# Last-stage products placed one slot later than their transposes, and one interleaved sequence for the end of the kernel

**Trace summary.** One profiled execution on the slowest core, in us unless ns is written; L12 is line 12 of the kernel. 1 busy time (PEld: TensorE's weight loads), 2 busy tenths in 40 slices (PEclk: granted clock), 3 DMA queues, 4 the chain that ended last, 5 costly groups with the idle time before them and its releaser, 6 DMA issues.

```text
span 764.4 us, 33976 instructions
## 1 busy us (share of the span) xinstructions
PE 702.8 (92%) x15594; PEld 582.4 (76%) x15594; DVE 551.6 (72%) x1039; ACT 279.1 (37%) x503; POOL 103.1 (13%) x191
## 2 busy tenths in 40 slices
PE   8799998989999999888879999997999999999965
PEld 7687886767777777676869898976887888877854
DVE  6799757868788777776764363448996777887764
ACT  4533342434535434353753342435442211121121
POOL 3210121111020110200001010102110101211121
PEclk9899999999999999999989999999999999999998
DMA  8334000010101001100220030005300000000001
GB/s 293 110 116 121 3 6 3 7 58 4 59 4 59 4 16 47 59 5 4 97 98 1 1 124 1 1 6 169 119 12 3 3 3 3 3 16 17 15 15 56
DMA packets 16654, 33.32 MB, mean 44 GB/s; under 512 B 2048, under 2 KB 2176, under 8 KB 16512
## 3 DMA queue, kind: packets, MB, share of 16 engines
q1 hardware_dynamic: 15856, 29.95, 11.5%
q0 software_dynamic: 512, 1.05, 0.7%
q10 hardware_dynamic: 144, 0.15, 0.1%
HBM read 29.05 MB, written 2.10 MB: 41 GB/s over the span
## 4 chain that ended last, share of the span: by engine, by line
PE 72%; DVE 14%; issue 9%; ACT 3%; POOL 2%; DMA 0%; DVEq 0%; ACTq 0%; POOLq 0%
PE ps L1255 15%; PE ps L1121 11%; PE ps L1462 10%; PE ps L1125 10%; PE ps L1123 10%; PE ps L1495 6%; PE ps L1155 3%; PE ps L1276 2%; PE ps L1245 2%; DVE stats L767 2%; PE ps L1317 1%; DVE row_max L788 1%; DVE sc L786 1%; DVE den L933 1%; PE ps L1286 1%
## 5 line engine op out<-in xcount | busy, mean ns | idle before, releaser
L1121 PE MATMUL ps<-wt,a_hi 128*128 128x512 f32 x252 | 105.5, 418 | 0.3 <-issue 0.2
L1125 PE MATMUL ps<-wt,a_lo 128*128 128x512 f32 x252 | 100.5, 399 | 0.0
L1123 PE MATMUL ps<-wt,a_hi 128*128 128x512 f32 x252 | 100.0, 397 | 0.0
L1255 PEld LDWEIGHTS ps<-solve 32*32 32x32 f32 x5120 | 71.0, 105 | 29.5 <-issue 21.2
L1255 PE MATMUL ps<-solve 32*32 32x64 f32 (+1 forms) x5120 | 79.9, 212 | 13.9 <-issue 8.3
L443 POOL TENSOR_SCALAR norm<-mean_var 128x1 f32<-128x1 f32 x48 | 13.9, 289 | 576.9 <-DVE mean_var L768 576.3
L1462 PE MATMUL ps<-a_hi,wt 128*128 128x256 f32 x320 | 76.3, 280 | 1.6 <-issue 1.2
L1462 PE MATMUL ps<-a_lo,wt 128*128 128x256 f32 x320 | 76.0, 279 | 0.0
L532 ACT ACTIVATE ex<-sc 128x512 f32<-128x512 f32 x32 | 20.2, 632 | 149.0 <-DVE sc L789 148.9
L1462 PEld LDWEIGHTS ps<-a_hi,wt 128*128 128x128 f32 x320 | 60.0, 188 | 2.1 <-issue 1.3
L512 ACT ACTIVATE xn<-xres,norm 128x512 f32<-128x512 f32 x48 | 38.9, 812 | 62.0 <-POOL norm L449 61.9
(11 more groups left out here) (133 smaller groups left out, 1441.8 us busy)
## 6 DMA issues: line engine op xcount, KB each, us to landing
raw<-gate_w SPq DMA_DIRECT2D x3, 1024.0 KB, 5.2
raw<-up_w SPq DMA_DIRECT2D x3, 1024.0 KB, 5.4
raw<-down_w SPq DMA_DIRECT2D x3, 1024.0 KB, 5.5
raw<-a_wqkv SPq DMA_DIRECT2D x3, 1024.0 KB, 5.2
raw<-x_wo SPq DMA_DIRECT2D x2, 1024.0 KB, 6.5
raw<-a_wo SPq DMA_DIRECT2D x2, 1024.0 KB, 5.3
out<-xres SPq DMA_DIRECT2D x8, 256.0 KB, 2.0
xres<-x SPq DMA_DIRECT2D x1, 1280.0 KB, 10.1
```

Of the source, the lines that this page charges most:

```text
L1121: nc.tensor.matmul(dst, hi(k), w_hi_of(k), start=(k == 0), stop=False)
L1123: nc.tensor.matmul(dst, hi(k), w_lo_of(k), start=False, stop=False)
L1125: last = nc.tensor.matmul(dst, lo(k), w_hi_of(k), start=False, stop=(k == nk - 1))
L1255: last = nc.tensor.matmul(dst(h, rows), lhs(h, rows), rhs(h, rows), start=True, stop=True)
```

**Timings so far.**

| | us |
|---|---|
| median of 3 runs (lowest to highest) | 768.02 (766.23 to 769.65) |
| the profiled execution, its own time | 766.29 |
| span of the profiled execution | 764.4 |
| TensorE busy (share of the span) | 702.8 (92%) |
| VectorE busy | 551.6 (72%) |
| ScalarE busy | 279.1 (37%) |
| GpSimd busy | 103.1 (13%) |

**Task.**

```python
def _layernorm(x, axis=-1, eps=1e-05):
    m = jnp.mean(x, axis=axis, keepdims=True)
    v = jnp.var(x, axis=axis, keepdims=True)
    return (x - m) / jnp.sqrt(v + eps)

def _L1_attn_ref(hidden_states, qkv_w, qkv_b, out_w, out_b, alibi_slopes):
    B, S, D, H = (2, 512, 512, 16)
    HD = D // H
    b, s, d = hidden_states.shape
    qkv = hidden_states @ qkv_w.T + qkv_b
    q, k, v = jnp.split(qkv, 3, axis=-1)
    ...
    scores = jnp.einsum('bqhd,bkhd->bhqk', q, k) * scale
    rel = (pos[None, :] - pos[:, None]).astype(jnp.float32)
    bias = alibi_slopes[:, None, None] * rel
    causal = pos[None, :] <= pos[:, None]
    scores = jnp.where(causal[None, None], scores + bias[None], NEG)
    attn = jax.nn.softmax(scores, axis=-1)
    out = jnp.einsum('bhqk,bhkd->bqhd', attn, v).reshape(b, s, d)
    out = out @ out_w.T + out_b
    return out

def _L1_ffn_ref(x, weight, bias):
    ...
    bw = binarize_weight(weight)          # sign(weight) * mean |weight| of the row
    return jnp.einsum('bsi,oi->bso', x, bw) + bias

x = x + _L0_xattn_ref(_layernorm(x), ctx_512, ...)
x = x + _L0_attn_ref(_layernorm(x), ...)
x = x + _L0_ffn_ref(_layernorm(x), ...)
x = x + _L1_xattn_ref(_layernorm(x), ctx_512, ...)
x = x + _L1_attn_ref(_layernorm(x), ...)
x = x + _L1_ffn_ref(_layernorm(x), ...)
```

**Patch.**

- The sign product of f1 tile n moves one slot later than its layer-norm transpose, in slot 36+n, ahead of the product of the slot's probabilities with v. Its scaling and addition follow in the same slot on VectorE, after the q, k and v of the next tile. The statistics of f1 come later in VectorE's slot.
- The sequence of slots ends at 38, without the out product of tile 37, its residual and the transpose of f1 tile 3. A function `tail` for TensorE, ScalarE and VectorE writes out the rest in one list each: attention of slot 39, the last three out products and f1 tiles 3 to 7. The sign products of tiles 3 to 7 go to the PSUM banks of v, q, k, v, q, so that they wait for neither bank KK nor for the one before. The product of tile 6 is cut after four matmuls by the transpose of tile 7.
- GpSimd adds the out bias of a1 to the residual stream, after the normalised copy of the tile is made, instead of VectorE ahead of each residual addition.

```diff
--- before.py
+++ after.py
@@ -92,14 +92,16 @@
 CLEAR_AT = 3
 
 
-F1_STATS, F1_SIGN, F1_ADD = 34, 35, 36
-LAST_SLOT = F1_ADD + TILES - 1
+F1_STATS, F1_LN, F1_SIGN = 34, 35, 36
+WOVEN = 5 * TILES - 2
+SIGN_BANK_OF_LAST = {3: "v", 4: "q", 5: "k", 6: "v", 7: "q"}
+SIGN_CUT = 5
 
 
 def ln_order():
 
     order = []
-    for slot in range(-3, LAST_SLOT + 1):
+    for slot in range(-3, F1_STATS + TILES):
         if slot + 3 < 5 * TILES:
             order.append(slot + 3)
         if 0 <= slot - F1_STATS < TILES:
@@ -228,6 +230,7 @@
         gu_mm, silu_ready, fused, fuse_hi, fuse_ready, down_mm = (
             sem("gu_mm"), sem("silu_ready"), sem("fused"), sem("fuse_hi"), sem("fuse_ready"), sem("down_mm"))
         bias_added, sign_mm, stored = sem("bias_added"), sem("sign_mm"), sem("stored")
+        out_bias_added = sem("out_bias_added")
         f1_scaled, f1_done = sem("f1_scaled"), sem("f1_done")
 
         def quarter_of(unit_mem, i):
@@ -247,7 +250,7 @@
 
 
         A0 = stage_tiles("a0")
-        RUN1, RUN2 = range(-3, 2 * TILES + 1), range(3 * TILES - 1, LAST_SLOT + 1)
+        RUN1, RUN2 = range(-3, 2 * TILES + 1), range(3 * TILES - 1, WOVEN + 1)
 
         def in_run(g, first=0):
 
@@ -279,12 +282,15 @@
 
             return [5 * TILES + g - first] if 0 <= g - first < TILES else []
 
+        def f1_tile(n):
+            return 5 * TILES + n
+
         def f1_index(g):
             return g - 5 * TILES
 
         def sign_bank(g):
 
-            return {TILES - 2: B_Q, TILES - 1: B_K}.get(f1_index(g), B_KK)
+            return {"q": B_Q, "k": B_K, "v": B_V}.get(SIGN_BANK_OF_LAST.get(f1_index(g)), B_KK)
 
         def ctx_index(g):
             return g if kind(g) == "x0" else TILES + g - stage_tiles("x1")[0]
@@ -426,11 +432,17 @@
 
             def add_bias(g):
 
-                if g == stage_tiles("f1")[0]:
-                    pool.wait_ge(a1_vec_loaded, 48)
                 pool.wait_ge(xn_ready, LN_AT[g] + 1)
                 nc.gpsimd.tensor_tensor(xres[:, g % TILES, :], xres[:, g % TILES, :], bias_bc[:, 1, :],
                                         ALU.add).then_inc(bias_added, 1)
+
+            def add_out_bias(g):
+
+                if g == stage_tiles("a1")[0]:
+                    pool.wait_ge(a1_vec_loaded, 48)
+                pool.wait_ge(xn_ready, LN_AT[g] + 1)
+                nc.gpsimd.tensor_tensor(xres[:, g % TILES, :], xres[:, g % TILES, :], bias_bc[:, 0, :],
+                                        ALU.add).then_inc(out_bias_added, 1)
 
             load_ctx(0)
             load_ctx(1)
@@ -452,6 +464,8 @@
                     nc.gpsimd.memset(kT_bd[:], 0.0).then_inc(bd_cleared, 1)
                 if i and LN_ORDER[i - 1] in stage_tiles("f1"):
                     add_bias(LN_ORDER[i - 1])
+                if i and LN_ORDER[i - 1] in stage_tiles("a1"):
+                    add_out_bias(LN_ORDER[i - 1])
                 if g - 2 in A0:
 
                     for which, dst in enumerate((q_sb, k_sb)):
@@ -629,12 +643,27 @@
                     take_v(g + 1)
                 if normalised_here(g) and (not is_attn(g) or g >= F1_STATS):
                     normalise(g + 3)
-                for f in f1_at(g, F1_SIGN):
-                    split_a(f)
+                if g < WOVEN:
+                    for f in f1_at(g, F1_LN):
+                        split_a(f)
                 for f in f1_at(g, F1_STATS):
                     normalise(f)
                 if g == SIGN_AT:
                     prepare("sign")
+
+            def tail():
+
+                split_a(f1_tile(3))
+                exponentials(WOVEN + 1)
+                split_o(WOVEN)
+                split_a(f1_tile(4))
+                split_o(WOVEN + 1)
+                normalise(f1_tile(5))
+                split_a(f1_tile(5))
+                normalise(f1_tile(6))
+                split_a(f1_tile(6))
+                normalise(f1_tile(7))
+                split_a(f1_tile(7))
 
             act.dma_start(cst[:], consts).then_inc(consts_loaded, 16)
             first_split(0)
@@ -685,6 +714,7 @@
                     prepare(name)
             for g in RUN2:
                 slot(g)
+            tail()
 
 
         @block.vector
@@ -876,7 +906,7 @@
                 t = g % TILES
                 dve.wait_ge(y_mm, attn_index(g) + 1)
                 if kind(g) == "a1":
-                    step(nc.vector.tensor_tensor(xres[:, t, :], xres[:, t, :], bias_bc[:, 0, :], ALU.add))
+                    dve.wait_ge(out_bias_added, g - stage_tiles("a1")[0] + 1)
                 nc.vector.tensor_tensor(xres[:, t, :], xres[:, t, :], ps[:, B_Y, :], ALU.add).then_inc(x_new, 1)
 
             def take_a(g):
@@ -1000,24 +1030,18 @@
                     residual(g - 2)
                     sum_p()
                 o_norm(g - 1)
-                if not is_attn(g):
-                    for f in f1_at(g, F1_STATS):
-                        ln_stats(f)
-                for f in f1_at(g, F1_ADD):
-                    scale_sign(f)
                 if is_attn(g):
                     alibi_shift(g) if kind(g) == "a1" else causal_shift(g)
+                for f in f1_at(g, F1_SIGN):
+                    split_a(f)
                 stats_next(g)
-                if is_attn(g):
-                    for f in f1_at(g, F1_STATS):
-                        ln_stats(f)
                 if is_attn(g):
                     transpose_p(g)
                 split_o(g - 1)
-                for f in f1_at(g, F1_ADD):
-                    add_sign(f)
                 if is_attn(g):
                     sum_p()
+                for f in f1_at(g, F1_STATS):
+                    ln_stats(f)
                 for name in PREPARE_AT.get(g, ()):
                     prepare(name)
                 rotate_q(g + 1)
@@ -1030,9 +1054,43 @@
                     take_rest(g + 1)
                 take_a(g + 2)
                 for f in f1_at(g, F1_SIGN):
-                    split_a(f)
-                if g != 2 * TILES:
+                    scale_sign(f)
+                if g not in (2 * TILES, WOVEN):
                     residual(g - 1)
+                for f in f1_at(g, F1_SIGN):
+                    add_sign(f)
+
+            def tail():
+
+                last = WOVEN + 1
+                o_norm(WOVEN)
+                alibi_shift(last)
+                split_a(f1_tile(3))
+                transpose_p(last)
+                sum_p()
+                split_o(WOVEN)
+                residual(WOVEN - 1)
+                scale_sign(f1_tile(3))
+                o_norm(last)
+                split_a(f1_tile(4))
+                ln_stats(f1_tile(5))
+                add_sign(f1_tile(3))
+                residual(WOVEN)
+                split_o(last)
+                ln_stats(f1_tile(6))
+                scale_sign(f1_tile(4))
+                add_sign(f1_tile(4))
+                split_a(f1_tile(5))
+                residual(last)
+                ln_stats(f1_tile(7))
+                split_a(f1_tile(6))
+                scale_sign(f1_tile(5))
+                add_sign(f1_tile(5))
+                split_a(f1_tile(7))
+                scale_sign(f1_tile(6))
+                add_sign(f1_tile(6))
+                scale_sign(f1_tile(7))
+                add_sign(f1_tile(7))
 
             ln_stats(0)
             first_split(0)
@@ -1236,16 +1295,21 @@
                 pe.wait_ge(sign_done, 1)
                 pe.wait_ge(a_ready, i + 1)
                 if sign_bank(g) == B_KK:
-                    pe.wait_ge(o_lo_ready, min(attn_index(n + F1_SIGN - 1) + 1, 4 * TILES))
-                    pe.wait_ge(f1_scaled, n)
+                    pe.wait_ge(o_lo_ready, attn_index(n + F1_SIGN - 1) + 1)
+                elif n == 3:
+                    pe.wait_ge(v_ready, 4 * TILES)
+                elif n < 6:
+                    pe.wait_ge(qk_ready, 4 * TILES)
                 else:
-                    pe.wait_ge(qk_ready, 4 * TILES)
+                    pe.wait_ge(f1_scaled, n - 2)
                 for k in range(KT):
                     for j, part in enumerate((a_hi, a_lo)):
                         last = nc.tensor.matmul(ps[:, sign_bank(g), :], part[:, i % 2, k, :],
                                                 weight(UNITS[UNIT["sign"]][2][0], k), start=(k == 0 and j == 0),
                                                 stop=(k == KT - 1 and j == 1))
-                last.then_inc(sign_mm, 1)
+                        if k == KT - 1 and j == 1:
+                            last.then_inc(sign_mm, 1)
+                        yield
 
             def blocks(dst, lhs, rhs, hs=slice(0, NH)):
 
@@ -1312,7 +1376,7 @@
                 else:
                     pe.wait_ge(o_lo_ready, attn_index(g))
                     if g + 1 > F1_SIGN:
-                        pe.wait_ge(f1_scaled, g + 1 - F1_SIGN)
+                        pe.wait_ge(f1_scaled, min(g + 1, WOVEN + 1) - F1_SIGN)
                 for k in range(KT):
```

(33 more changed lines are left out.)

**Estimate beforehand.** TensorE was taken to bound the kernel up to slot 38, latency behind 740 us. The terms 1 + 7.5 + 1.3 + 1 = 10.8 us, off 768.0, gave about 757 us, range 752.5 to 762.5 us.

**Effect.** Faster: a run takes 1.3% less time than it did.

The changed kernel takes 754.73 us in the median (753.42 to 761.24, 4 runs), beside 768.05 us (766.23 to 769.65, 4 runs) of the kernel before. The ratio is 0.9866, 95% interval 0.9823 to 0.9908. The profiled execution took 755.59 us, with a span of 753.5 us: 10.9 us less than before. The medians lie 13.3 us apart, so the two profiles show 10.9 us of it and the rest is spread between executions. The 754.73 us lie in the forecast range, 2.3 us under the forecast of 757.

The account below looks back on a forecast made before the run.

Parts of the forecast that it names:

- Attention slots: Up to slot 38: shorter waits of a sign product no longer following its own transpose give 1 us over all slots.
- The waits at the end: From 722 us on, other products put into TensorE's 9.9 us of waits give 7.5 us back; tile 7's chain keeps the rest.
- The clock: At the last sign product: with fewer gaps the clock stays up, 1.86 us in place of 3.21, so 1.3 us.
- Scaling earlier and a shorter list of VectorE: On VectorE: scaling and adding tile by tile earlier, and bias additions that leave it, give a further 1 us.
- The way to the other side: In eight slots GpSimd's passes slow VectorE, in the tail fixed lists spread waits: 8 us lost, 772 us, chance 0.03 slower.

**Why the prediction was right, and where its terms were off.**

The forecast was 757 us, from 1 us of shorter waits in the attention slots, 7.5 us of waits filled at the end, 1.3 us of clock and 1 us from earlier scaling and a shorter list of VectorE. Measured were 754.73 us against 768.05, a ratio of 0.9866, and 10.9 us between the two profiled spans (764.4 and 753.5). The terms below are read from these two profiles; the 2.4 us by which the medians lie further apart are in no term.

**The main cause.** Before, TensorE stood still for 9.9 us between 722 us and the end: 4.1 us until the low parts of the last tiles were there (the low part is what VectorE takes from PSUM after ScalarE has taken the high part, and the sign product needs both), 3.1 us for the probabilities of the last attention tile, 1.7 us for a PSUM bank and 1.0 us ahead of an out product. The written-out tail puts products of other tiles into each of these places, and of the same waits 1.0 us is left. That the gain hangs on this order of TensorE's products, one run shows: with each of the last five sign products put directly behind its own transposes, and everything else as in the changed kernel, the kernel took 771.59 us, 1.0105 of the kernel before (1.0052 to 1.0158). TensorE then waited 9.6 us ahead of five sign products, and these took 15.4 us in place of 9.4. The kernel before had an out product in three of these five places, so that run is a worse order than the one replaced; it shows that the order is needed, and the waits that went show what it gave.

**Attention slots, forecast 1 us: 1.5 us, from another wait than the one named.** The forecast counted on sign products that wait less. In the slots no sign product waited before; the waits were those of the last stage's transposes, 0.9 us for the normalised tile and 0.7 us for the low part of the tile before. They are gone: by the lists, because these transposes now stand behind the slot's out product and VectorE takes the low part earlier. The same products, from the scores of slot 32 to the end of slot 38's product with v, took 124.3 us before and 122.8 us after, and 122.7 to 122.8 us in six further kernels with this move, among them three with the out bias on VectorE.

**The waits at the end, forecast 7.5 of 9.9 us: 6.8 us net.** The step was right and even too careful: 8.9 us went. But a wait of 2.1 us came that no row of the trace before showed, in the middle of the scores of the last attention tile. That the net is so near the 7.5 us is luck, two misses of opposite sign. What stays of the old ones is what was named, the chain of the last tile: 0.8 us ahead of its sign product.

**The clock, forecast 1.3 us: about 1.3 us.** The last sign product fell from 3.21 to 2.12 us, 1.1 us; the forecast compared it with 1.86 us, but a product behind a wait takes 2.11 us at full clock already in the kernel before. The granted clock is 1.00 from 740 us to the end, where it was 0.75 from 750 us on. The other slow stretch moved and stayed: before, the clock was 0.83 between 730 and 740 us, behind the wait for the probabilities, and the products from there to the next sign product took 1.5 us more than the same ones of the tile before (5.96 us against 4.49); now it is 0.83 between 720 and 730 us, behind the new gap, at 1.2 us (5.32 us, against 4.09 in a run that differs in sending all five last sign products to one bank, where the clock stayed full there). The Trainium skill says in "TensorE: Matmul & The Clock Gate", What's actually happening, that the throttled clock is the default and activity releases it. By that rule fewer gaps mean a faster product, and the traces agree: with the five gaps of 1.5 to 2.3 us, three of the five sign products behind them took 3.5 to 3.6 us, beside 1.87 us at full clock. Not every gap does this: one of the five took 2.09 us, and behind a gap of 2.37 us in the run with one bank the clock stayed at 1.00.

**Scaling earlier and a shorter list of VectorE, forecast 1 us: not shown.** With the out bias put back on VectorE the kernel took 754.33 us, 0.9878 of the kernel before (0.9854 to 0.9902), which can't be told from the changed one. One such addition, 0.70 us, then lies on the path to the end; but VectorE's list had room in the slots, where TensorE was busy without a gap either way. So this part of the change is neither the gain nor a loss. The term was mis-sized: behind the last product the end is 0.4 us shorter, and no more can be put down to it.

**The way to the other side, 772 us.** It named two things: eight more GpSimd passes over the residual stream that slow VectorE, and lists of one fixed order in which one wait holds all. Its own numbers, 8 us on 757, give 765; the rest up to 772 had no row. The passes did not slow the loop: GpSimd is busy 10.7 us more (103.1 to 113.8), 1.3 us a pass, while VectorE's additions to the stream in the loop take 0.69 us each and TensorE waits for nothing there. The Trainium skill's "SBUF — State Buffer", SBUF: two separate sides, says that GpSimd and VectorE lock one shared pair of ports against each other when a VectorE operation has two inputs in SBUF. The trace agrees in one place: an addition of VectorE that takes 0.69 us took 1.74 us beside GpSimd's last two bias additions. It stood off the critical path, and these are the f1 bias, which GpSimd adds in both kernels: in the kernel before three such additions beside it took 1.22 to 1.44 us. The other is real: with the move by one slot alone, in a loop that runs on to the end, the kernel took 771.28 us, 1.0095 of the kernel before (1.0069 to 1.0120). There the sign product stood ahead of the product with v also where no q, k and v products came before it, and waited 6.1 us for low parts and 5.2 us for a shared bank. With a free PSUM bank for each of the last sign products that became 765.04 us (1.0038, 1.0002 to 1.0073). The hand-written tail avoids this; the forecast saw the danger in the tail, and it was in the loop without one.

**Banks.** Free PSUM banks for the last five sign products were in no term of the forecast. With all five in one bank the kernel took 755.56 us, 0.9908 of the kernel before (0.9874 to 0.9942), with 5.7 us of waits for the bank. From the last attention scores on that took 3.9 us more than the changed kernel, and 2.3 us more than a run that differs from the changed kernel only in one store held back; by the ratios it is 3.2 us, with intervals that overlap. They help the order, and the order is the larger part.

The 10.9 us of the two profiled spans are then 1.5 (slots) + 6.8 (waits) + 1.3 (clock) + 0.4 (end) + 0.6 us that lie ahead of slot 32, and 0.3 us that are in none of these. The part ahead of slot 32 varies more than this between executions: in the five kernels with the tail, whose TensorE lists are alike up to there, slot 32's scores began between 593.6 and 598.1 us. So the agreement of the sum with the forecast 10.8 us to a tenth is luck, helped by a term of 1 us that isn't shown and by a gap that was not foreseen. What isn't luck is the main step: the waits at the end can be filled with the products of other tiles, and most of the gain is there.

**What to carry to other kernels.**

Where the last tiles of a pipeline have no neighbours left, read the waits of the bounding engine one by one and put into each a product that is already able to run; a pause ahead of a product can cost twice, once as a wait and again as a slow product behind it (9.6 and 6.1 us with five such pauses). An order that is good while every slot is full can lose at the end of the loop (the move by one slot gave 1.5 us in the slots and lost 8.8 us behind them), so the same move is to be judged there by itself. Work taken off an engine that has room, like the eight bias additions here, is worth nothing that can be measured.

**What the runs showed of the hardware that was not expected.**

TensorE can stand still in the middle of a list of small matmuls that wait for nothing. When the 128 products with v of slot 38 are followed at once by the 128 scores of slot 39, each with a weight load of its own, it stops after 51 or 52 of the scores: for 2.1 us in the changed kernel, 2.3, 2.4, 1.7 and 2.3 us in the other four kernels with the tail. In the kernel before, other products stood between these two groups, and neither group had a gap. The place is the same in all five, with the store of a tile beside it or held back, so it isn't that store. That the instructions of the many short matmuls arrive more slowly than they run would explain the fixed place, and the DMA records fit it without showing it: in all five kernels one transfer of 16 KB on the queue for instructions begins 0.6 to 1.8 us ahead of the gap and takes 0.9 to 1.6 us, and TensorE goes on 1.9 to 2.9 us after it has landed. Which engine it is for isn't in the records, and no run here separates the two groups to try it, so this stays open. The cost is the gap itself and, in four of the five, a low clock behind it: in the changed kernel four transposes in 1.04 us that take 0.59 us at full clock. In the run with one bank for all, the clock stayed at 1.00 behind the gap and they took 0.59 us.
